# A graph attention stage in two passes instead of one, with rows scaled by GpSimd

**Trace summary.** How to read it: one execution, slowest core, us unless ns; L and a number is a source line. 1 busy time by engine, 2 the same in 40 slices (tenths; PEclk the granted TensorE clock), 3 DMA queues, 4 the chain that set the end, 5 groups by cost and what they waited for, 6 DMA issues and landing times. The chain is left out here.

```text
span 9422.5 us, 155371 instructions
## 1 busy us (share of the span) xinstructions
PE 7624.8 (81%) x38400; PEld 4762.1 (51%) x38401; DVE 4037.7 (43%) x9289; ACT 3255.1 (35%) x5403; POOL 5567.4 (59%) x5492
## 2 busy tenths in 40 slices
PE   1998888888888576666667999999999888888886
PEld 1554444444444366555554444444444655566664
DVE  5887777774444366666654110000011332332333
ACT  4012334565555476666552000000000332332332
POOL 4888788877777010000003666676766677777775
PEclk6999999999999766666667999999999999999998
DMA  4233445566666443333325999999998322322222
GB/s 121 75 105 123 150 162 177 201 231 219 212 223 224 160 145 129 118 112 106 99 93 197 332 322 345 337 334 337 330 339 289 94 78 76 78 78 78 78 77 67
DMA packets 563155, 1661.17 MB, mean 176 GB/s; under 512 B 115314, under 2 KB 312030, under 8 KB 519495
## 3 DMA queue, kind: packets, MB, share of 16 engines
q1 hardware_dynamic: 352666, 1182.75, 35.8%
q0 software_dynamic: 206976, 473.99, 16.9%
q10 hardware_dynamic: 3312, 1.94, 0.1%
HBM read 1174.46 MB, written 483.82 MB: 176 GB/s over the span
## 5 line engine op out<-in xcount | busy, mean ns | idle before, releaser
L913 PE MATMUL wide<-ring 128*128 128x392 bf16 x14112 | 2501.0, 339 | 496.2 <-DVE ring L843 259.5
L520 POOL DMA_INDIRECT z_got<-z_table,z_idx x1568 | 2113.4, 1348 | 597.6 <-issue 430.2
L913 PEld LDWEIGHTS wide<-ring 128*128 128x128 bf16 x14112 | 1408.5, 100 | 1588.5 <-issue 820.9
L1672 POOL DMA_INDIRECT sorted_recs<-dn_rec_in,type_f x1568 | 1512.1, 964 | 735.2 <-issue 444.9
L1763 POOL DMA_INDIRECT l_rows<-h_table,l_recs x1568 | 1558.6, 994 | 520.1 <-issue 477.5
L1487 PE MATMUL wide<-stream,X 128*128 128x512 f32 (+1 forms) x2548 | 1048.1, 571 | 23.5 <-DVE X L1613 17.8
L1046 POOL TENSOR_TENSOR row_scale<-rows,rel 128x8 f32<-128x8 f32 x196 | 38.9, 198 | 1451.2 <-ACT m_scale L1150 1451.2
L1206 PE MATMUL wide<-rows,onehot 128*128 128x130 f32 x3904 | 845.0, 403 | 42.7 <-issue 21.1
L373 PE MATMUL wide<-l_rows,l_onehot 128*128 128x128 f32 x3904 | 579.3, 310 | 366.6 <-DVE X L386 366.6
L1206 PEld LDWEIGHTS wide<-rows,onehot 128*128 128x128 f32 x3904 | 788.0, 308 | 91.8 <-issue 91.5
L1862 DVE TENSOR_TENSOR l_rows<-l_filters,l_rows 128x1024 f32<-128x1024 f32 x196 | 240.3, 1226 | 1327.9 <-DMA l_rows<-h_table,l_recs 1310.5
(11 more groups left out here) (262 smaller groups left out, 8640.2 us busy)
## 6 DMA issues: line engine op xcount, KB each, us to landing
stream<-w_dense SPq DMA_DIRECT2D x252, 1792.0 KB, 9.5
stream<-c_dense SPq DMA_DIRECT2D x84, 1792.0 KB, 9.2
z_edges<-z_got POOLq DMA_DIRECT2D x196, 528.0 KB
rows<-z_edges POOLq DMA_DIRECT2D x196, 528.0 KB
dst_bc<-in_dst_row SPq DMA_DIRECT2D x196, 512.0 KB, 3.6
c_dense<-A SPq DMA_DIRECT2D x49, 1568.0 KB
w_dense<-A SPq DMA_DIRECT2D x49, 1568.0 KB
c_dense<-H SPq DMA_DIRECT2D x49, 1568.0 KB
```

Source lines behind the costliest of these rows:

```text
L520: e.indirect_dma_start(out=z_got[:, s, t, :], out_offset=None, in_=z_table, in_offset=bass.IndirectOffsetOnAxis(ap=z_idx[:, s, t:t + 1], a ...
L913: ins = e.matmul(banks[:, bass.ds(to[v], 1), int(m > 0), 0:WC].rearrange("p a x -> p (a x)"), lhsT=slots[:, k, m * P:(m + 1) * P], rhs=slo ...
L1672: e.indirect_dma_start(out=sorted_recs, out_offset=bass.IndirectOffsetOnAxis(ap=pos_i[:, g * TILES + t:g * TILES + t + 1], axis=0), in_=re ...
```

**Timings so far.**

| | before |
|---|---|
| time, median of 3 (lowest to highest) | 9,425.1 us (9,419.57 to 9,426.43) |
| span of the profiled execution | 9,422.5 us |
| TensorE busy, whole span | 81% |
| VectorE, ScalarE, GpSimd busy, whole span | 43%, 35%, 59% |
| attention stage in the trace | from about 3,220 to about 5,045 us |
| busy of 500 us in it, 3,500 to 4,000 us | TensorE 345.91, VectorE 321.96, ScalarE 336.30, GpSimd 44.42 us |
| granted TensorE clock in those 500 us | 0.65 of full speed |
| granted clock from 8,000 to 8,500 us, in the last layer | 0.95 |

**Computes.**

```python
z = h @ W.T
s_src, s_dst = z @ w1, z @ w2
e = leaky_relu(s_src[src] + s_dst[dst], negative_slope=0.01)
rel_alpha = rel_emb[etype, 0]
m = segment_max(e, dst, num_segments=n)
num = exp(e - m[dst])
den = segment_sum(num, dst, num_segments=n)
alpha = num / den[dst]
h_agg = segment_sum((rel_alpha * alpha)[:, None] * z[src], dst, num_segments=n)
```

**Patch.** The source scores of all edges are kept in SBUF while GpSimd gathers the rows (s_all). The attention stage then has two passes over the 196 groups. The first, with all 244 visits, computes only the away tile, the spread source scores and the masked maximum of each node; at its end the parts q of all nodes are made at once. The second loads the destinations again, makes the away tile again and from it the mask, looks, scores and sums. Sums are plain additions without a rescale. GpSimd scales the rows of a group in one operation of 128x1024 in place of ScalarE's eight. In the second pass the looks use two PSUM banks and the masks two buffers, and the sums trail the looks by two groups instead of one. The rows lose the two columns that held the bf16 parts (132 to 130 floats), and two register tables become 16 bit.

```diff
             def put_group(g, s, landed):
                 e.wait_ge(s_zgot[s], landed)
                 e.sem_inc(note["pool"], 1)
+                e.tensor_copy(s_all[:, bass.ds(g * TILES, TILES)], z_got[:, s, :, S_SRC]).then_inc(s_kept_s, 1)
...
+                def scale_rows(g, s):
+                    e.wait_ge(s_scaled, g + 1)
+                    e.wait_ge(s_num, g + 2)
+                    e.sem_inc(note["pool"], 1)
+                    e.tensor_tensor(row_scale[:, :], rows[:, s, :, F], rel[:, bass.ds(g * TILES, TILES)], ALU.mult
+                                    ).then_inc(s_w_, 1)
+                    e.wait_ge(s_w_, g + 1)
+                    e.sem_inc(note["pool"], 1)
+                    e.tensor_tensor(rows[:, s, :, 0:F], rows[:, s, :, 0:F],
+                                    row_scale[:, :].unsqueeze(2).to_broadcast([P, TILES, F]), ALU.mult
+                                    ).then_inc(s_scaled, 1)
...
-                def scale_rows(g, s):
-                    e.wait_ge(s_w_, g + 1)
-                    e.sem_inc(note["act"], 1)
-                    for t in range(TILES):
-                        ins = e.activation(rows[:, s, t, 0:F], rows[:, s, t, 0:F], ACT.Copy,
-                                           scale=row_scale[:, t:t + 1])
-                    ins.then_inc(s_scaled, 1)
...
+                for half in range(2):
+                    with e.Fori(0, TURNS) as i:
+                        for s in range(SLOTS):
+                            e.wait_ge(s_bcf[s], i + (half * TURNS + 1))
+                            e.sem_inc(note["sp"], 1)
+                            e.dma_start(dst_bc[:, s, :],
+                                        T["dst_row"][bass.ds(i * SLOTS + s, 1), :].to_broadcast([P, GE])
+                                        ).then_inc(s_bc[s], 16)
+                    if half == 0:
+                        e.dma_start(iota[:, :], T["iota"].to_broadcast([P, NP_])).then_inc(s_iota, 16)
...
+                with e.Fori(0, TURNS) as i:
+                    load_turn(e, i, regs)
+                    for s in range(SLOTS):
+                        lo, hi = same_range(e, regs[s])
+                        e.wait_ge(s_bc[s], (i + 1) * 16)
+                        e.sem_inc(note["act"], 1)
+                        with e.Fori(lo, hi) as b:
+                            e.wait_ge(s_away_free, need)
+                            e.sem_inc(note["act"], 1)
+                            away_from(b, s, away[:, s % 2, :]).then_inc(s_away, 1)
+                            e.reg_add(c, c, 1)
+                            e.reg_mov(need, c)
+                        e.reg_mov(behind_2, behind_1)
+                        e.reg_mov(behind_1, c)
+                        e.reg_mov(need, behind_2)
+                        e.drain().then_inc(s_bcf[s], 1)
+
+                e.wait_ge(s_away_free, c)
+                e.sem_inc(note["act"], 1)
+                c = counter(e, "l0_act_masks", 1)
+                side, before = e.alloc_register("l0_act_side"), e.alloc_register("l0_act_before")
+                e.reg_mov(before, 0)
+
+                def masks(s, i):
+                    lo, hi = same_range(e, regs[s])
+                    e.wait_ge(s_bc[s], (i + (TURNS + 1)) * 16)
+                    e.sem_inc(note["act"], 1)
+                    with e.Fori(lo, hi) as b:
+                        e.reg_alu(side, c, 1, op=ALU.bitwise_and)
+                        e.wait_ge(s_ot, c)
+                        e.sem_inc(note["act"], 1)
+                        far = flat(away[:, bass.ds(e.snap(side, min_val=0, max_val=1), 1), :])
+                        away_from(b, s, far).then_inc(s_far, 1)
+                        e.wait_ge(s_far, c)
+                        e.wait_ge(s_look, c)
+                        e.sem_inc(note["act"], 1)
+                        e.activation(mask_t[:, bass.ds(e.snap(side, min_val=0, max_val=1) * GE, GE)], far,
+                                     ACT.Relu, scale=-1.0, bias=one_f[:, 0:1]).then_inc(s_ot, 1)
+                        e.reg_add(c, c, 1)
+                    e.drain().then_inc(s_bcf[s], 1)
+
+                def numerators(g, s, turn):
+                    e.wait_ge(s_rows[s], (turn + 1) * 16)
+                    e.wait_ge(s_ee, g + 3)
+                    e.sem_inc(note["act"], 1)
+                    e.activation(rows[:, s, :, F], e_edge[:, :], ACT.Exp).then_inc(s_num, 1)
+
+                e.sem_inc(s_look, 2)
+                e.sem_inc(s_ot, 2)
+                with e.Fori(0, TURNS) as i:
+                    load_turn(e, i, regs)
+                    for s in range(SLOTS):
+                        g = i * SLOTS + s
+                        if s:
+                            numerators(g - 1, s - 1, i)
+                        else:
+                            with e.If(i > 0):
+                                last = e.snap(before, min_val=0, max_val=TURNS - 1)
+                                numerators(last * SLOTS + (SLOTS - 1), SLOTS - 1, last)
+                        masks(s, i)
+                    e.reg_mov(before, i)
+                numerators(NG - 1, SLOTS - 1, TURNS - 1)
...
+                with e.Fori(0, TURNS) as i:
+                    for s in range(SLOTS):
+                        e.wait_ge(s_rowed_free, i * SLOTS + (s + 1))
+                        e.sem_inc(note["pe"], 1)
+                        for t in range(TILES):
+                            ins = e.matmul(rowed[s % 2][:, t * P:(t + 1) * P],
+                                           lhsT=spread[:, s, t * P:(t + 1) * P].bitcast(bf16),
+                                           rhs=s_turned_all[:, bass.ds(i * P, P)], start=True, stop=True)
+                        ins.then_inc(s_rowed, 1)
...
+                e.wait_ge(s_q, 1)
+                    load_turn(e, i, regs)
+                        if s < 2:
+                            with e.If(i > 0):
+                                sums(e.snap(back[s], min_val=0, max_val=NG - 1), SLOTS - 2 + s,
+                                     *same_range(e, kept[s]))
+                            sums(i * SLOTS + (s - 2), s - 2, *same_range(e, regs[s - 2]))
+                        looks(i * SLOTS + s, s)
+                    keep_last(e, regs, kept)
+                    for n in range(2):
+                        e.reg_mov(back[n], i * SLOTS + (SLOTS - 2 + n))
+                for n in range(2):
+                    sums(NG - 2 + n, SLOTS - 2 + n, *same_range(e, kept[n]))
...
+                c = counter(e, "l0_dve_away")
+                regs, kept = turn_registers(e, "l0_dve")
+                with e.Fori(0, TURNS) as i:
+                    load_turn(e, i, regs)
+                    for s in range(SLOTS):
+                        lo, hi = same_range(e, regs[s])
+                        e.wait_ge(s_rowed, i * SLOTS + (s + 1))
+                        e.sem_inc(note["dve"], 1)
+                        with e.Fori(lo, hi) as b:
+                            e.reg_add(c, c, 1)
+                            e.drain()
+                            e.wait_ge(s_away, c)
+                            e.sem_inc(note["dve"], 1)
+                            e.tensor_tensor_reduce(out=unused, in0=rowed[s % 2], in1=away[:, s % 2, :],
+                                                   scale=1.0, scalar=low, op0=ALU.subtract, op1=ALU.max,
+                                                   accum_out=small[:, 17:18])
+                            e.drain().then_inc(s_away_free, 1)
+                            e.tensor_tensor(top_node[:, bass.ds(b, 1)], top_node[:, bass.ds(b, 1)], small[:, 17:18],
+                                            ALU.max)
+                        e.drain().then_inc(s_rowed_free, 1)
...
-                    e.scalar_tensor_tensor(out=to, in0=to, scalar=m_scale[:, bass.ds(scale, 1)], in1=new[:, 0:MW],
-                                           op0=ALU.mult, op1=ALU.add)
-                    e.tensor_tensor(deg, deg, new[:, MW:SW_], ALU.add)
-
...
+                def scores(g, s):
+                    e.wait_ge(s_looked, g + 1)
+                    e.sem_inc(note["dve"], 1)
+                    e.tensor_reduce(look_all[:, :, :].rearrange("p t c -> p (t c)"),
+                                    looks_at[s % 2].rearrange("p (n k) -> p n k", k=3), AX, ALU.add)
+                    e.drain()
+                    e.wait_ge(s_num, g + 1)
+                    e.sem_inc(note["dve"], 1)
+                    e.tensor_tensor(e_edge[:, :], s_all[:, bass.ds(g * TILES, TILES)], look_all[:, :, 0], ALU.add)
+                    e.drain()
+                    e.scalar_tensor_tensor(out=e_edge[:, :], in0=e_edge[:, :], scalar=SLOPE, in1=e_edge[:, :],
+                                           op0=ALU.mult, op1=ALU.max)
+                    e.drain()
+                    e.tensor_tensor(e_edge[:, :], e_edge[:, :], look_all[:, :, 1], ALU.subtract).then_inc(s_ee, 1)
+                    load_turn(e, i, regs)
+                            scores(i * SLOTS + (s - 1), s - 1)
```

(125 more changed lines are left out.)

298 lines of the change are left out of this document (94 added, 204 removed).

**Outcome.** New time over old: 1.1053, so slower.

| | before | changed |
|---|---|---|
| time, median (lowest to highest) | 9,424.5 us (9,419.57 to 9,426.43) | 10,411.4 us (10,410.56 to 10,422.56) |
| ratio of changed to before | | 1.1053, 95% interval 1.1037 to 1.1069 |
| span of the profiled execution | 9,422.5 us | 10,410.0 us |

The account below looks back on a forecast made before the run. The prediction took a ring of waits, not one engine, to bound the attention stage. First pass 605 us, second 1,570 and some 30 made about 2,200 us, 380 more than before: 9,800 us, between 9,620 and 9,930.

Parts of the forecast that it names:

- Slower: Whole kernel: the change makes it slower, chance 0.90; within 0.2% had 0.02, faster 0.08.
- the attention stage: The stage with the two passes: about 2,200 us after the change, 380 us more than before.
- the sum: Attention stage: 605 us first pass, 1,570 us second pass and some 30 us for other parts, about 2,200 us.
- GpSimd's additional small copies: In the gathering: GpSimd's added small copies hide behind TensorE; no time was given for them.
- The first pass: Added pass, set by VectorE with nothing overlapping it: 244 x 2.0 + 196 x 0.6 = 605 us.
- The second pass: Remaining loop: 196 single visits at 6.9 us and 48 extra visits at 4.5 us, 1,570 us.
- a ring of scores, issue, one-hot, sums and looks: Second pass, single visit: these steps and handovers follow one another, about 6.9 us where it was 6.7.
- taking the scaling off ScalarE: Attention stage: the change takes the row scaling, 2.4 us a group, off ScalarE.
- GpSimd's scaling: Second pass: GpSimd's row scaling has several us of slack in the ring.
- Lead-in and transition: Attention stage: parts of all source scores, transition between the passes and reload of iota, some 30 us.
- The other side of the forecast: Second pass at clock 0.95: sums fall 266 us, issue in both passes 200 us, kernel about 9,340 us; faster, chance 0.08.

**Why the prediction was right or wrong.**

The forecast was 9,800 us, between 9,620 and 9,930; the kernel took 10,411. Slower was right, and the attention stage lost time in the way that was forecast, but about half of the loss came from a step that the sum did not have.

**The main cause it missed: two register tables narrowed to 16 bits.** This is the step that failed: the sum put the stage ahead of the attention at nothing, and it grew by 483 us. The prediction spoke of the stage ahead of the attention only to say that GpSimd's additional small copies hide behind TensorE. That holds: with everything else of the change in place and the tables back in 32 bits, the building stage ended within 6 us of where it did before. But the diff also turned two tables that TensorE and ScalarE load into registers from 32-bit into 16-bit ones, and the prediction gave that no term. With the two tables alone in 16 bits the kernel before took 9,910.3 us instead of 9,431.7, 479 us more; with them back in 32 bits the changed kernel took 9,956.4 us, some 455 less than 10,411.

The loads themselves are in the traces. Each brings eight values from a table in SBUF into registers. With 32-bit values the median was 0.55 us on ScalarE and 0.59 us on TensorE; with 16-bit values it was 5.2 us (1.9 to 7.0) on ScalarE's 98 loads and 1.9 us (up to 7.6) on TensorE's 196. What makes some of them three to four times as long as the shortest is not shown. The kernel pays about 2 us for each (374 us with TensorE's table alone in 16 bits, 198 us with ScalarE's alone), less than ScalarE's loads grew, as it seems because part of a stall hides behind other work; TensorE, busy for 2,501 of 2,968 us in this stage, had little slack. Part of the loss is clock: with the 16-bit tables the granted clock of the stage was 0.91 instead of 0.95, and the same matmuls were busy for about 128 us longer. With the tables alone in 16 bits both effects were there (2,628 us at 0.91), with them back in 32 bits both were gone (2,506 us at 0.96).

The Trainium skill, "Runtime: NRT & Kernel Launch", section "Instruction fetch mechanics", gives a register load about 200 ns for each register, even in bulk, for loads that the page describes as coming from HBM. The shortest 16-bit loads here, from SBUF, are near that, 1.92 us for eight or 0.24 us a register. The 32-bit loads do not: 0.55 us for eight is 0.07 us a register, and here the measurement decides.

**The attention stage: right in sign and form, too low by about 110 us.** From the end of building to the last sum it took 2,371 us, 493 more than before; forecast were some 380 more.

- The first pass was priced at 605 us, 2.0 us a visit and 0.6 us a group, as VectorE's alone. It took 648 us, and VectorE sets most of it: its maxima take 1,284 ns each as before, and the other engines' waits end at VectorE. A group with one visit took 2.36 us, less than the 2.6 priced. Two things were left out. A second visit in a group took 2.86 us, because VectorE waits 1.2 us for ScalarE, which makes the away tile for it only after the first maximum. And once in a turn of four groups, 48 times, VectorE begins about 1.0 us later, 0.6 us of it the load of the block numbers into registers. 196 x 2.36 + 48 x 2.86 + 48 x 1.02 is 649 us.
- The second pass was priced at 1,570 us, as a ring of scores, issue, one-hot, sums and looks (steps that wait for one another in a circle) of 6.9 us for a group with one visit, and 4.5 us for each of 48 second visits. The ring is there: 7.4 us in the timeline of one group, with scores 1.16 us instead of 0.9 and sums 3.83 instead of 3.6; the timeline of the kernel before already had sums of 3.83 us. A second visit cost about 5.3 us (fitted over the start times of all groups). The pass took 1,660 us. Against the 1,815 us from first maximum to last sum before, it wins 155 us, and the first pass costs 648. The difference is the 493 us.
- That this ring alone limits the second pass was an inference too far. With the one-hots made ahead of the scores TensorE's wait for them fell from 475 to 12 us, and the kernel took 10,389 us, about 30 less. A group with one visit got about 1 us shorter (7.24 to 6.26 us) and a second visit about 2.2 us dearer (5.3 to 7.5 us). TensorE's wait for masks grew from 8.5 to 214 us: a second ring, scores to exponential to masks to looks, took over, by the waits and the code. That taking the scaling off ScalarE won little may have the same reason; it was not tried alone.
- GpSimd's scaling had slack, as forecast. It takes 2.3 us a group beside sums of 3.8.
- Lead-in and transition were priced at some 30 us: the time from the last building matmul to the first maximum is 60 us, before it was 63, and from the end of the last maximum to the first looks it is 6 us. These parts cost next to nothing.

**The other side of the forecast** was a high clock in the second pass, worth 266 us. It did not come: the granted clock was 0.65 in the stage before and 0.65 in the second pass, 0.50 in the first, and the sums cost 844.0 us after 845.0.

**What to carry to other kernels.**

Read every line of a diff that changes a type, even of a table of a few kilobytes on one partition: a table made narrower to make room can sit in the loop of the busiest engine, and register loads are not counted as busy: on the page they show as idle time put down to issue, and only the rows of the line that loads give their durations. A pass split off from a loop costs its full length unless something else runs beside it; price what it takes out of the remaining loop by the ring of waits that closes there, not by the busy time that disappears. When one wait is removed from such a ring, look for the next one behind it before counting the gain.

**What the hardware showed beyond the question.**

GpSimd's operations take longer when VectorE works on two SBUF tensors at the same time, and the other way round. In the changed kernel GpSimd's multiplication of eight elements (L1046) falls together with the one-hots; from 4,365 to 6,030 us, by line:

```profile
L1050 POOL TENSOR_TENSOR rows<-rows,row_scale 128x1024 f32<-128x1024 f32 x196 | 453.1, 2312 | 35.4 <-POOL row_scale L1046 35.4
L374 DVE TENSOR_TENSOR onehot<-iota,dst_f 128x512 f32 x488 | 336.9, 690 | 191.6 <-issue 101.9 <-PE wide L1242 89.8
...
L1046 POOL TENSOR_TENSOR row_scale<-rows,rel 128x8 f32<-128x8 f32 x196 | 123.4, 630 | 349.5 <-ACT rows L1160 268.3 <-issue 81.1
```

The same stretch of the changed kernel with one thing swapped, VectorE making the one-hots ahead of the scores:

```profile
L374 DVE TENSOR_TENSOR onehot<-iota,dst_f 128x512 f32 x488 | 444.5, 911 | 504.7 <-PE wide L1242 464.5 <-issue 40.2
L1050 POOL TENSOR_TENSOR rows<-rows,row_scale 128x1024 f32<-128x1024 f32 x196 | 388.7, 1983 | 35.5 <-POOL row_scale L1046 35.5
```

There L1046 has a median of 193 ns against 614 ns, the scaling (L1050) a median of 1,896 ns against 2,314, and now it is VectorE's one-hots that take up to 2.38 us and 911 ns on average. The timeline of that kernel shows a one-hot that starts in the middle of the scaling and ends 0.5 us after it:

```profile
4601.56 1.90 POOL L1050 TENSOR_TENSOR rows<-rows,row_scale 128x1024 f32<-128x1024 f32 x1 [0.18 <-POOL row_scale L1046]
4602.47 1.52 DVE L374 TENSOR_TENSOR onehot<-iota,dst_f 128x512 f32 x1 [1.91 <-PE wide L1242]
```

The Trainium skill, "SBUF — State Buffer", section "SBUF: two separate sides", says that VectorE and GpSimd share a pair of ports that one of them holds for a whole instruction when a VectorE operation with two SBUF inputs meets a GpSimd operation that reads SBUF. The rows here agree: 0.42 us is added to each operation of the one and 0.22 us on average to those of the other, depending on who comes first. Whether the ports are the whole of these additions was not tried.
